# Products without a reader in the waits of TensorE: four normalisations, the first round and the last tail of a six-layer stage

## Chip, cores and metric

One core of a Trainium2 chip runs the whole program. The metric is the device time of one execution in microseconds (us). TensorE does products and transposes, VectorE (DVE) and ScalarE (ACT) read its banks of PSUM, GpSimd (POOL) works on SBUF, and SyncE (SP) issues the transfers. TensorE's clock has two levels, 1.2 and 2.4 GHz; the profile gives the granted one as 0.50 and 1.00.

## The reference

Two transformer layers with adaptive normalisation act on `x` of 4 batches x 512 tokens x 128 features, in float32. Cut to what matters:

```python
x = L0_attn_x
h = _layernorm(x) * (1 + ca) + sa            # adaln, call 0
x = x + ga * _L0_attn_ref(h, ...)            # convolutions, 4 layers of linear attention, feed-forward
h = _layernorm(x) * (1 + cb) + sb            # call 1
x = x + gb * _L0_ffn_ref(h, ...)             # 16 experts, top 4
h = _layernorm(x) * (1 + ca) + sa            # call 2, with layer 1's own ca, sa
x = x + ga * _L1_attn_ref(h, ...)            # causal attention
h = _layernorm(x) * (1 + cb) + sb            # call 3
x = x + gb * _L1_ffn_ref(h, ...)
# _L1_ffn_ref: six times
#   x = attn_layer(shift_tokens(x), Wqkv[i], q_scale[i], k_scale[i], Wo[i]) + x   # 16 heads of 64, window 32
#   x = ffn_layer(shift_tokens(x), ln_g[i], ln_b[i], W1[i], b1[i], W2[i], b2[i]) + x
```

## The kernel before

The stages run one after the other, each in blocks that all engines enter and leave together: setup, convolutions with linear attention, experts, causal attention, and `windowed_layers`. `X` (the running sum) and `H` (the normalised input) hold features on partitions and 2048 tokens along them; each engine works off its own program in order, with semaphores between.

`adaln` (L297) is called at the head of four stages. TensorE transposes the sixteen tiles of 128 tokens of `X` into four banks `psX` (L325). DVE takes the statistics of each (L355, L358), the inverse root for all (`rsqrt`), and the shift (L361). ScalarE scales the tiles of batches 0 and 1 (L342) and DVE those of 2 and 3 (L366) into `yn`. TensorE transposes them back into `psB` in the order of batches 0, 2, 1, 3 (L333), each four tiles waiting for their batch, and ScalarE (L347) and DVE (L371) apply gain and shift into `H`.

`windowed_layers` (L1509) runs 24 rounds: six layers x four batches. A round has 24 units, for each of four token tiles (k) four `P` units (two of queries, two of keys) and two `V` units. A unit is three matmuls with operands split in a high and a low part (L1784) into one of two banks `psP`; before the third and any later unit, TensorE waits until the unit two before has been read (`free`). The squares (`Sq`, L1867), the rotation (`AB`, L1944 to L1952), the norms (`R`, L1957), POOL's root (`Ra`, L81 and L84) and scaling (`nm`, L2054) lead to the transposes `T` (L1793), then scores `S`, softmax, transposes `At` (L1822) and values `Av` (L1840). The output projection `wo0`, `wo1` (L1728) and the tail follow in the bank `psF`, in `mm_tail`: `tr` (L1735, transposes of the shifted sum), `back` (L1739, transposes of the normalised rows), three pairs `g`, `a` (L1750) and `w2` (L1754). Each step of the tail waits for ScalarE, DVE, POOL or a transfer that has read the one before.

The order on each engine is written out by hand in `ORDER`, as words such as `P2.1` with a hyphen for each round that it lags; `turns` runs it. Through the middle of the stage the tail of one round lies between units of later rounds. In the first turn nothing of an earlier round lies between the units, and in the last ones nothing of a later round lies between the steps of the tail. A float32 product of 512 columns is two records of 128x512 in the profile; a transpose is one, and so is each of the three matmuls of a unit.

Of the kernel before, what the change touches and what calls it, by code (L numbers as in the profile page):

```python
# [19 lines left out]
NB, N = 4, 512  # L20
# [4 lines left out]
class Chain:  # L25
# [11 lines left out]
    def wait(self, mark):  # L37
        self.eng.wait_ge(self.sem, self.base + mark)
# [255 lines left out]
            ch.link(dve.tensor_copy(c.band_bf[:, :, :], c.band[:, :, :]))  # L294


def adaln(c, layer, part, loads=None, yn=None):  # L297


    nc, n = c.nc, f"n{layer}{part}_"  # L300
    NT = NB * TILES
    if yn is None:
        yn = c.sb(n + "yn", [128, NT, D])
    stats = c.sb(n + "stats", [128, NT, 6])
    mv = c.sb(n + "mv", [128, NT, 2])
    rs = c.sb(n + "rs", [128, 3, NT])
    shift = c.sb(n + "shift", [128, NT])
    psX = [c.ps(n + f"psX{b}") for b in range(NB)]
    psB = [c.ps(n + f"psB{b}") for b in range(NB)]
    s_tr, s_yn_act, s_yn_dve, s_bk, s_rs, s_ch = c.adaln_sems  # L310
    call = 2 * layer + part
    gain = lambda b: c.mods[:, layer, 3 * part + 1, b:b + 1]
    add = lambda b: c.mods[:, layer, 3 * part, b:b + 1]
    with nc.Block() as block:  # L314
        if loads is not None:
            @block.sync
            def _(sp):
                loads(sp)

        @block.tensor  # L320
        def _(pe):
            for b in range(NB):
                for t in range(TILES):
                    at = b * N + 128 * t
                    last = pe.transpose(psX[b][:, 128 * t:128 * t + 128], c.X[:, at:at + 128], c.ident[:, :])  # L325
                last.then_inc(s_tr, 1)
            for b in (0, 2, 1, 3):
                if b < 2:
                    pe.wait_ge(s_yn_act, call * 2 + b + 1)
                else:  # L330
                    pe.wait_ge(s_yn_dve, call * 2 + b - 1)
                for t in range(TILES):
                    last = pe.transpose(psB[b][:, 128 * t:128 * t + 128], yn[:, b * TILES + t, :], c.ident[:, :])  # L333
                last.then_inc(s_bk, 1)

        @block.scalar
        def _(act):
            act.wait_ge(s_rs, call + 1)
            for b in range(2):
                for t in range(TILES):  # L340
                    k = b * TILES + t
                    last = act.activation(yn[:, k, :], psX[b][:, 128 * t:128 * t + 128], ACT.Identity,  # L342
                                          bias=shift[:, k:k + 1], scale=rs[:, 0, k:k + 1])
                last.then_inc(s_yn_act, 1)
            for b in range(2):
                act.wait_ge(s_bk, call * NB + 2 * b + 1)
                act.activation(c.H[:, b * N:(b + 1) * N], psB[b][:, :], ACT.Identity, bias=add(b), scale=gain(b))  # L347

        @block.vector
        def _(dve):  # L350
            ch = Chain(dve, s_ch, 2 * NT + 9, call)
            for b in range(NB):
                dve.wait_ge(s_tr, call * NB + b + 1)
                for t in range(TILES):
                    mark = ch.inc(dve.bn_stats(stats[:, b * TILES + t, :], psX[b][:, 128 * t:128 * t + 128]))  # L355
            ch.wait(mark)
            for k in range(NT):
                mark = ch.inc(dve.bn_aggr(mv[:, k, :], stats[:, k, :]))  # L358
            ch.wait(mark)
            rsqrt(dve, ch, rs[:, 0, :], mv[:, :, 1], rs[:, 1, :], rs[:, 2, :], 1e-5, ALU.add)  # L360
            dve.scalar_tensor_tensor(out=shift[:, :], in0=mv[:, :, 0], scalar=-1.0, in1=rs[:, 0, :], op0=ALU.mult,  # L361
                                     op1=ALU.mult).then_inc(s_rs, 1)
            for b in range(2, NB):
                for t in range(TILES):
                    k = b * TILES + t
                    last = dve.tensor_scalar(yn[:, k, :], psX[b][:, 128 * t:128 * t + 128], mv[:, k, 0:1],  # L366
                                             rs[:, 0, k:k + 1], ALU.subtract, ALU.mult)
                last.then_inc(s_yn_dve, 1)
            for b in range(2, NB):
                dve.wait_ge(s_bk, call * NB + 2 * (b - 2) + 2)  # L370
                dve.tensor_scalar(c.H[:, b * N:(b + 1) * N], psB[b][:, :], gain(b), add(b), ALU.mult, ALU.add)  # L371
            ch.end()


def convolutions(c, loads):
# [15 lines left out]
    with ExitStack() as inner:  # L391
        outer, c.stage = c.stage, inner
        adaln(c, 0, 0, weights)
        c.stage = outer
# [124 lines left out]
class FeedForwardWeights:  # L519
# [9 lines left out]
    def loads(self, sp):  # L529
        sp.dma_start(self.w1[:, :], self.ins["w_ff0a"]).then_inc(self.sem, 16)  # L530
        sp.dma_start(self.w2[:, :, :], self.ins["w_ff0b"]).then_inc(self.sem, 16)
        sp.dma_start(self.cols[:, :], self.ins["cols_ff0"]).then_inc(self.sem, 16)
# [451 lines left out]
def experts(c):  # L984
# [55 lines left out]
    with ExitStack() as inner:  # L1040
        outer, c.stage = c.stage, inner
        adaln(c, 0, 1, loads)
        c.stage = outer
# [254 lines left out]
def causal_attention(c):  # L1298
# [16 lines left out]
    with ExitStack() as inner:  # L1315
        outer, c.stage = c.stage, inner
        adaln(c, 1, 0, loads)
        c.stage = outer
# [190 lines left out]
def windowed_layers(c, out):  # L1509
# [10 lines left out]
    ROUNDS = DEPTH * NB  # L1520
    QKV = 3 * HEADS * DH
    UP, UR, UV, UE = 24, 16, 2 * TILES, 2 * NBLK
# [7 lines left out]
    w_1 = c.sb("w_1", [D, 2 * FF])  # L1530
# [39 lines left out]
    s = {k: c.sem("w_s_" + k) for k in names}  # L1570
# [32 lines left out]
    psP = [c.ps(f"w_psP{j}") for j in range(2)]  # L1603
# [3 lines left out]
    psF = c.ps("w_psF")  # L1607
# [68 lines left out]
    with nc.Block() as block:  # L1676
        @block.sync
        def _(sp):
# [38 lines left out]
                sp.dma_start(out[:, b * N:(b + 1) * N], c.H[:, b * N:(b + 1) * N]).then_inc(s["xst"], 16)  # L1717
            sp.wait_ge(s["xst"], 32 + 16 * NB)

        def mm_tail(pe, f, r, layer):  # L1720
            if f[:2] == "wo":
                half = int(f[2])
                if half == 0:
                    pe.wait_ge(s["wo"], (layer + 1) * 16)
                    pe.wait_ge(s["ot"], (r + 1) * NBLK)
                    wait(pe, s["out"], r)
                for pair in range(4 * half, 4 * half + 4):
                    last = pe.matmul(psF[:, :], w_o[:, pair, :], oT[:, pair, :], start=(pair == 0),  # L1728
                                     stop=(pair == PAIRS - 1), skip_group_check=True)
                if half == 0:  # L1730
                    return
            elif f == "tr":
                pe.wait_ge(s["xsf"], (r + 1) * 32)
                for t in range(TILES):
                    last = pe.transpose(psF[:, 128 * t:128 * (t + 1)], xsf[:, 128 * t:128 * (t + 1)], c.ident[:, :])  # L1735
            elif f == "back":
                pe.wait_ge(s["yn"], r + 1)
                for t in range(TILES):
                    last = pe.transpose(psF[:, 128 * t:128 * (t + 1)], yn[:, t, :], c.ident[:, :])  # L1739
            elif f[0] in "ga":  # L1740
                k = int(f[1])
                at, m = CH[k]
                if f[0] == "g":
                    pe.wait_ge(s["wf"], (layer + 1) * 48)
                    pe.wait_ge(s["xn"], r + 1)
                    wait(pe, s["hh"], 3 * r + k)
                    at += FF
                else:
                    pe.wait_ge(s["gg"], 3 * r + k + 1)
                last = pe.matmul(psF[0:m, :], w_1[:, at:at + m], xn[:, :], start=True, stop=True)  # L1750
            else:
                pe.wait_ge(s["hh"], 3 * r + 3)
                for k, (at, m) in enumerate(CH):
                    last = pe.matmul(psF[:, :], w_2[0:m, k, :], hh[0:m, k, :], start=(k == 0), stop=(k == 2))  # L1754
            last.then_inc(s["f"], 1)

        @block.tensor
        def _(pe):
# [12 lines left out]
            def step(kind, k, j, r, b, layer):  # L1771
                if kind in "PV":
                    at = j if kind == "P" else 4 + j
                    u = 6 * k + at
                    if u == 0:
                        pe.wait_ge(s["wl"], layer * NB + 6 if layer else 1)
                        pe.wait_ge(s["xl"], r + 1)
                    elif r == 0 and k == 0:
                        pe.wait_ge(s["wl"], at + 1)
# [3 lines left out]
                    for n, (x, w) in enumerate(terms):  # L1783
                        last = pe.matmul(psP[u % 2][:, :], x[r % 2][:, tt], w[:, layer % 2, ww], start=(n == 0),  # L1784
                                         stop=(n == len(terms) - 1))
# [10 lines left out]
                elif kind == "S":  # L1796
# [3 lines left out]
                    for h in range(2):  # L1800
                        rows = slice(64 * h, 64 * h + QB)
                        pe.matmul(psS[:, h, 0:4 * KEYS], c.ident_bf[rows, :], c.band_bf[rows, min(k, 1), :], start=True,  # L1802
                                  stop=False, skip_group_check=True)
                    for g in range(2):
                        for n in range(2):
                            at = QB * (e + 2 * n)
                            slot = KEYS * (2 * g + n)
                            for c4 in range(4):
                                for h in range(2):
# [4 lines left out]
                                                     stop=True, skip_group_check=True)  # L1814
# [10 lines left out]
                elif kind == "Av":  # L1825
# [9 lines left out]
                    for h in range(2):  # L1835
                        for c4 in range(4):
                            for g in range(2):
                                for n in range(2):
# [4 lines left out]
                                                     skip_group_check=True)  # L1843
# [316 lines left out]
```

## Time and profile before

| what | value |
|---|---|
| median of 3 runs | 2385.68 us (2383.3 to 2389.93) |
| the profiled execution | 2394.28 us, span 2392.7 us |
| mean granted clock of TensorE | 0.963 |
| TensorE matmul busy | 2209.9 us (92%), 33332 records |
| DVE, ScalarE, POOL busy | 1786.4 (75%), 1730.1 (72%), 1238.2 us (52%) |
| `windowed_layers`, first unit | starts at 771.31 us |

The chain of work that ended last lies on TensorE for 50% of the span. Busy time of TensorE's matmuls is modelled, since they are pipelined: a record's end lies a little behind the point at which the next can start. The granted clock has to be read beside it, since the same matmul takes twice as long at the lower level.

### The profile page before, as it was taken

The page shows a single profiled execution, that of the slowest core. Times are in us where ns is not written, and L with a number is a line of the kernel's source. Part 1 is how long each engine was busy: PE and PEld are TensorE (multiplying, and loading weights), DVE is VectorE, ACT ScalarE, POOL GpSimd, SP SyncE. Part 2 cuts the span into 40 slices and gives each one's busy share as a digit, 9 for nine tenths or more (in the row PEclk, how much of TensorE's full clock was granted, in tenths as well). Part 3 has the DMA queues.
Part 4 walks back from the last instruction along what each step waited for, and adds up shares of the span by engine and source line. Part 5 has one row for each costly group of instructions (what it writes and reads, how often), then busy time and mean ns, then how long its engine had stood idle before and what let it go on. Part 6 is the DMA issues. An engine that isn't in the chain of part 4 may idle for free.

```text
span 2392.7 us, 82108 instructions
## 1 busy us (share of the span) xinstructions
PE 2209.9 (92%) x33332; PEld 1573.3 (66%) x33332; DVE 1786.4 (75%) x3567; ACT 1730.1 (72%) x3982; POOL 1238.2 (52%) x2002
## 2 busy tenths in 40 slices
PE   6799679999976799999999999999999999999986
PEld 3478358888855566666766666666666676666662
DVE  3477377777777778888888888888888888888851
ACT  2255468888855578888888887887877888878870
POOL 0177010000000677777777777777777777776750
PEclk9899889999997899999999999999999999999996
DMA  2000022211102111112211111111111221111010
GB/s 89 10 1 2 2 96 76 80 64 70 71 2 82 28 51 53 49 49 60 58 51 51 45 53 53 51 47 55 53 51 51 56 61 45 58 53 54 25 40 22
DMA packets 40968, 117.74 MB, mean 49 GB/s; under 512 B 7953, under 2 KB 13393, under 8 KB 37777
## 3 DMA queue, kind: packets, MB, share of 16 engines
q1 hardware_dynamic: 40592, 112.49, 15.9%
q8 instruction: 266, 4.36, 0.8%
q14 instruction: 110, 0.89, 0.1%
HBM read 50.48 MB, written 2.23 MB: 22 GB/s over the span
## 4 chain that ended last, share of the span: by engine, by line
PE 50%; DVE 8%; ACT 5%; issue 3%; POOL 1%; DMA 0%; ACTq 0%; SPq 0%; POOLq 0%; DVEq 0%
PE w_psP L1784 13%; PE w_psT L1793 7%; PE w_psF L1728 7%; PE w_psS L1811 6%; PE w_psO L1840 6%; PE w_psF L1750 4%; PE w_psF L1754 3%; PE w_psT L1822 3%; ACT w_pb L1892 2%; DVE w_nrm L1957 2%; PE w_psS L1802 2%; ACT w_kT L1884 1%; DVE w_psP L1950 1%; DVE w_bb L1949 1%; DVE w_ab L1952 1%
## 5 line engine op out<-in xcount | busy, mean ns | idle before, releaser
L2054 POOL TENSOR_TENSOR w_ab<-w_ab,w_nrm 128x512 f32<-128x512 f32 x384 | 396.4, 1054 | 8.4 <-POOL w_nrm L84 8.4
L1892 ACT ACTIVATE w_pb<-w_psS,w_mx 128x64 f32<-128x64 f32 x1536 | 350.7, 347 | 2.6 <-PE w_psT L1822 1.0
L1784 PE MATMUL w_psP<-w_hi,w_xh 128*128 128x512 f32 x576 | 319.7, 555 | 33.5 <-DVE w_ab L1952 19.2
L2070 POOL TENSOR_TENSOR w_pb<-w_pb,w_sm 128x512 f32<-128x512 f32 x192 | 200.5, 1044 | 222.4 <-DVE w_sm L1970 222.4
L1957 DVE TENSOR_REDUCE w_nrm<-w_sq 128x8 f32<-128x512 f32 x384 | 251.9, 672 | 66.1 <-ACT w_sq L1867 66.1
L2046 POOL TENSOR_TENSOR w_ab<-w_ab,w_bb 128x512 f32<-128x512 f32 x192 | 245.5, 1279 | 87.3 <-DVE w_bb L1945 81.9
L1867 ACT ACTIVATE w_sq<-w_psP 128x512 f32<-128x512 f32 x384 | 235.6, 614 | 74.3 <-PE w_psP L1784 41.3
L1793 PE MATMUL w_psT<-tables_all,w_ab 128*128 128x128 f32 x1536 | 241.4, 280 | 7.3 <-POOL w_ab L2054 1.9
L1197 DVE TENSOR_TENSOR e_glo<-e_hh,e_ghi 128x512 fp32r<-128x512 f32 x256 | 169.5, 686 | 92.9 <-ACT e_ghi L1151 92.8
L1784 PE MATMUL w_psP<-w_lo,w_xh 128*128 128x512 f32 x576 | 229.5, 398 | 0.0
L1784 PE MATMUL w_psP<-w_hi,w_xl 128*128 128x512 f32 x576 | 229.1, 398 | 0.0
L1145 ACT ACTIVATE e_hh<-e_psH,e_cols 128x512 f32<-128x512 f32 x256 | 175.7, 687 | 55.2 <-PE e_psH L1067 54.0
L1793 PEld LDWEIGHTS w_psT<-tables_all,w_ab 128*128 128x128 f32 x1536 | 174.5, 141 | 61.3 <-ACT w_pT L1898 13.6
L1341 POOL MEMSET a_sc<- 128x256 f32 (+2 forms) x6 | 2.9, 525 | 385.2 <-POOLq L314 385.2
L1728 PE MATMUL w_psF<-w_oT,w_o 128*128 128x512 f32 x384 | 172.6, 593 | 0.9 <-DVE H L1997 0.9
L1811 PE MATMUL w_psS<-w_kT,w_qT 64*32 64x64 f32 x12288 | 169.1, 224 | 1.5 <-issue 1.4
L1784 PEld LDWEIGHTS w_psP<-w_hi,w_xh 128*128 128x128 f32 x576 | 109.9, 191 | 89.2 <-issue 49.0
L1750 PE MATMUL w_psF<-w_hh,w 128*128 128x512 f32 (+1 forms) x288 | 155.9, 624 | 7.3 <-ACT w_yn L1916 4.5
L1968 DVE TENSOR_REDUCE w_sm<-w_pb 128x8 f32<-128x512 f32 x192 | 129.9, 677 | 36.8 <-ACT w_pb L1892 36.7
L1944 DVE TENSOR_TENSOR w_ab<-w_psP,w_tabs 128x512 f32<-128x512 f32 x192 | 131.5, 685 | 34.2 <-ACT w_sq L1867 33.5
L1874 ACT ACTIVATE w_v<-w_psP 128x512 f32<-128x512 f32 x96 | 57.4, 598 | 134.4 <-PE w_psP L1784 134.4
L1151 ACT ACTIVATE e_ghi<-e_hh 128x512 fp32r<-128x512 f32 x256 | 154.0, 631 | 0.0
(294 smaller groups left out, 5387.0 us busy)
## 6 DMA issues: line engine op xcount, KB each, us to landing
X<-tables_layer SPq DMA_DIRECT2D x48, 384.0 KB, 3.7
X<-w_v SPq DMA_DIRECT2D x48, 384.0 KB, 3.6
e_gb<-gate_rows SPq DMA_DIRECT2D x16, 1024.0 KB, 4.8
e_raw<-in_w_moe SPq DMA_DIRECT2D x32, 256.0 KB, 5.2
w_raw<-in_w_qkv SPq DMA_DIRECT2D x20, 384.0 KB, 4.0
X<-tables_layer SPq DMA_DIRECT2D x48, 128.0 KB, 3.9
w_o<-in_w_o SPq DMA_DIRECT2D x6, 512.0 KB, 5.6
w_xs<-H SPq DMA_DIRECT2D x24, 128.0 KB, 2.2
```

What stands on the lines that cost most here:

```text
L1145: act.activation(hh[b % 2][:, j, :], psH[j][:, :], ACT.Gelu, bias=b1(e, j)).then_inc(s["hh"], 1)
L1728: last = pe.matmul(psF[:, :], w_o[:, pair, :], oT[:, pair, :], start=(pair == 0), stop=(pair == PAIRS - 1), skip_group_check=True)
L1750: last = pe.matmul(psF[0:m, :], w_1[:, at:at + m], xn[:, :], start=True, stop=True)
L1784: last = pe.matmul(psP[u % 2][:, :], x[r % 2][:, tt], w[:, layer % 2, ww], start=(n == 0), stop=(n == len(terms) - 1))
L1793: last = pe.transpose(psT[:, 128 * q:128 * (q + 1)], ab[:, k % 2, j, 128 * q:128 * (q + 1)], c.ident[:, :])
L1811: last = pe.matmul(psS[QB * c4:QB * c4 + QB, h, slot:slot + KEYS], qT[t % 2][rows, 4 * g + c4, at:at + QB], kT[rows, 4 * g + c4, 128 * t + ...
L1867: act.activation(sq[:, i % 2, :], psP[j % 2][:, :], ACT.Square).then_inc(s["sq"], 1)
L1892: last = act.activation(pb[k % 2][:, n, :], psS[:, j, KEYS * q:KEYS * (q + 1)], ACT.Exp, bias=mx[:, n:n + 1])
L1957: dve.tensor_reduce(nrm[k // 2][:, 0, 8 * (i % 8):8 * (i % 8) + 8], sq[:, i % 2, :].rearrange("p (h d) -> p h d", d=DH), AX_X, ALU.add).th ...
L2046: pool.tensor_tensor(a, a, bb[:, i % 2, :], ALU.add).then_inc(s["ad"], 1)
L2054: pool.tensor_tensor(a, a, nrm[k // 2][:, 1, 8 * (i % 8):8 * (i % 8) + 8].unsqueeze(2).to_broadcast([128, 8, DH]), ALU.mult).then_inc(s["n ...
L2070: pool.tensor_tensor(p, p, sm[k % 2][:, :].unsqueeze(2).to_broadcast([128, PAIRS, KEYS]), ALU.mult).then_inc(s["pn"], 1)
```

## The change

A helper issues products whose result nobody reads, into a bank that is free at that place:

```diff
+def keep_busy(pe, bank, weights, moving, count):
+    for _ in range(count):
+        pe.matmul(bank, weights, moving, start=True, stop=True, skip_group_check=True)
 def adaln(c, layer, part, loads=None, yn=None):
                 last.then_inc(s_tr, 1)
+            keep_busy(pe, psB[3][:, :], c.ident[:, :], c.X[:, 0:N], 5)
             for b in (0, 2, 1, 3):
...
+        WAITS = {"tr": 3, "back": 5, "g": 1, "a": 1, "w2": 1}
+
         def mm_tail(pe, f, r, layer):
+            if r == ROUNDS - 1 and f[:2] != "wo":
+                pe.wait_ge(s["vx"], ROUNDS * UV)
+                keep_busy(pe, psP[0][:, :], c.ident[:, :], w_1[:, 0:N], WAITS[f if f in WAITS else f[0]])
             if f[:2] == "wo":
...
                 if kind in "PV":
                     at = j if kind == "P" else 4 + j
                     u = 6 * k + at
+                    if r == 0:
+                        keep_busy(pe, psF[:, 0:N // 2], c.ident[:, :], c.H[:, 0:N // 2], 1)
                     if u == 0:
```

Each call of `adaln` gets five products of 512 columns between its two sets of transposes. In the last round each step of the tail after the output projection gets products of 512 columns ahead of its own wait: three before `tr`, five before `back`, one before each `g` and `a` and one before `w2`. A wait for the last evacuation of a value unit stands ahead of them. In the first round each of the 24 units gets one product of 256 columns ahead of its wait. All are float32, with the identity as weights.

## Rows read from the trace of the kernel before

**Rows 1.** Equal stretches: length, busy us per engine, granted clock, DMA share, GB/s
```profile
1500.00:1550.00 50.00, 49.60 (x958) 35.13 (x957) 43.51 (x82) 38.19 (x100) 37.51 (x53) 1.00 0.19 51
...
2350.00:2400.00 50.00, 22.56 (x34) 6.77 (x32) 7.08 (x18) 2.83 (x4) 2.38 (x12) 0.64 0.08 27
```
**Rows 2.** Timeline of the third `adaln`: start, us, what, idle before and releaser
```profile
689.23 3.54 PE L325 MATMUL n_psX<-tables_all,X 128*128 128x128 f32 x16 [3.69 <-PEq L1047]
...
697.08 2.91 ACT L342 ACTIVATE n_yn<-n_psX,n_shift,n_rs 128x128 f32<-128x128 f32 x8 [14.52 <-DVE n_shift L361]
...
698.64 3.68 PE L333 MATMUL n_psB<-tables_all,n_yn 128*128 128x128 f32 x16 [5.87 <-ACT n_yn L342]
...
702.35 0.81 DVE L371 TENSOR_SCALAR H<-n_psB,mods 128x512 f32<-128x512 f32 x1 [0.90 <-PE n_psB L333]
```
**Rows 3.** Fine stretches of the third `adaln`
```profile
692.00:694.00 2.00, 0.77 (x5) 0.48 (x3) 1.97 (x12) 0.00 (x0) 0.00 (x0) 0.87 0.00 0
...
700.00:702.00 2.00, 2.00 (x11) 1.91 (x9) 0.81 (x1) 1.15 (x2) 0.00 (x0) 0.50 0.00 0
```
**Rows 4.** Timeline of the first `adaln` (one row) and the fourth
```profile
24.18 3.28 PE L333 MATMUL n_psB<-tables_all,n_yn 128*128 128x128 f32 x16 [5.82 <-ACT n_yn L342]
...
750.32 1.94 PE L325 MATMUL n_psX<-tables_all,X 128*128 128x128 f32 x16 [0.97 <-PEq L1336]
...
759.14 3.68 PE L333 MATMUL n_psB<-tables_all,w_ab 128*128 128x128 f32 x16 [6.88 <-ACT w_ab L342]
```
**Rows 5.** Timeline of TensorE, last two tails
```profile
2325.32 1.12 PE L1750 MATMUL w_psF<-w_hh,w 128*128 128x512 f32 x2
...
2345.98 7.11 PE L1728 MATMUL w_psF<-w_oT,w_o 128*128 128x512 f32 x16 [0.94 <-DVE H L1997]
2356.77 0.65 PE L1735 MATMUL w_psF<-tables_all,w_xsf 128*128 128x128 f32 x4 [3.69 <-DMA w_xsf<-H]
2363.61 1.11 PE L1739 MATMUL w_psF<-tables_all,w_yn 128*128 128x128 f32 x4 [6.18 <-DVE w_yn L1987]
2365.70 2.04 PE L1750 MATMUL w_psF<-w_hh,w 128*128 128x512 f32 x2 [0.98 <-issue]
2368.52 2.08 PE L1750 MATMUL w_psF<-w_hh,w 128*128 128x512 f32 x2 [0.78 <-ACT w_yn L1916]
...
2382.96 5.49 PE L1754 MATMUL w_psF<-w_hh,w 128*128 128x512 f32 x6 [0.84 <-DVE w_hh L1993]
```
**Rows 6.** Fine stretches of the last two tails
```profile
2329.00:2332.00 3.00, 2.30 (x30) 1.44 (x31) 0.75 (x1) 1.57 (x3) 0.24 (x1) 0.82 0.00 0
...
2356.00:2359.00 3.00, 0.65 (x4) 0.42 (x4) 1.27 (x8) 0.00 (x0) 0.14 (x1) 0.87 0.77 277
```
**Rows 7.** Chain of waits in the first round: start, us, what
```profile
777.75 1.53 PE w_psP L1784 x3
...
782.30 1.64 PE w_psP L1784 x6
...
792.39 0.45 POOL w_nrm L81
...
798.20 1.11 PE w_psT L1793 x4
...
807.88 1.60 PE w_psP L1784 x6
...
813.69 0.96 PE w_psP L1784 x3
...
817.66 0.44 POOL w_nrm L81
```
**Rows 8.** Timeline of TensorE in the first round (one) and before a resumption (one)
```profile
794.41 0.80 PE L1784 MATMUL w_psP<-w_hi,w_xh 128*128 128x512 f32 x1 [2.25 <-DVE w_ab L1952]
...
2329.70 1.13 PE L1750 MATMUL w_psF<-w_hh,w 128*128 128x512 f32 x2 [2.13 <-ACT w_yn L1916]
```
**Rows 9.** A fine stretch of the first round
```profile
794.00:798.00 4.00, 2.93 (x6) 1.82 (x6) 0.36 (x1) 1.16 (x2) 3.22 (x9) 0.50 0.02 6
```

## Prediction

> **What bounds the kernel now.** I read four views, in this order. The table of equal stretches comes first. In the steady rounds TensorE works 49.6 of 50 us at a granted clock of 1.00, but in the last stretch only 22.6 us, at 0.64 [rows 1]. So TensorE is the bound in the middle, and nothing that the change adds is there. It adds work only where TensorE stands idle or nearly so: the four calls of `adaln`, the first round and the last tail. There every product between two waits is on the path, and its price depends on which of two clocks (1.2 or 2.4 GHz) is granted. The timeline gives the waits, fine stretches give the clock beside them, and the chain of waits shows for the first round which pieces set the time.
>
> **Price of one product without a reader.** A float32 product of 512 columns is two matmul records. Cold, six records take 5.49 us and two take 2.08 [rows 5], so one more costs 3.41/4 = 0.85 us, a product 1.7. Warm, the pair at 2325.32 takes 1.12 us [rows 5]; at twice the clock a record costs 0.43 and a product 0.85. The 256-column products of the first round cost half: 0.43 warm, 0.85 cold. They have no wait of their own (the wait for `vx` in the last round has long been met), so what is queued behind them on TensorE is late only by the part that outlasts the wait that follows.
>
> **Part A, five products in each `adaln`.** In the third call the first sixteen transposes run 689.23 to 692.77 and TensorE then waits 5.87 us for the scaled rows, to 698.64 [rows 2]. The clock rose at the end of the first transposes (0.87 in 692 to 694), but it is lost again and the second sixteen run at 0.50 [rows 3]. They take 3.68 us [rows 2]; sixteen warm ones took 1.94 [rows 4]. Five warm products need 4.3 us and end at 697.1, inside the wait. If the first 3 us are still cold they need 4.3 + 1.5 = 5.8 us: just inside. All cold would be 5 x 1.7 = 8.5 us, 2.6 over. Of the gain not all is kept, for the transposes wait for ScalarE, which has its second group of rows ready at 697.08 + 2.91 = 699.99 [rows 2]. Half of the transposes follow that, 1.0 us warm, so they end near 701.1 instead of 702.32: 1.2 us. DVE's last pass, 702.35 now [rows 2], follows at once. In the first call the second transposes end at 24.18 + 3.28 = 27.46 [rows 4]; warm they end some 0.9 us earlier by the same pattern (TensorE starts 24.18 for 698.64, so the second rows are there at 25.5 and the end is at 26.6). I take 0.9 for the second call too, the same code behind the same kind of stage. In the fourth the transposes are already warm (1.94) and the wait is 6.88 us [rows 4]: the products end 2.6 us before the rows come, the clock may be lost again in that hole, and I take 0.6 of 1.2. Sum of A: -0.9 - 0.9 - 1.2 - 0.6 = -3.6 us; bounds -4.2 and, where the products run cold and overhang in two calls, +2. What is next late in each call is ScalarE's scaling, which no clock of TensorE moves.
>
> The Trainium skill (TensorE: Matmul & The Clock Gate, Part 4: PE-mode transpose) says that the fast clock doesn't engage for transposes, which don't count as activity in the same way. The trace differs twice: the clock rose after a run of transposes alone [rows 3], and sixteen of them took 1.94 us in place of 3.54 once it was up [rows 2, 4]. By that page part A would gain nothing.
>
> **Part B, the last tail.** After the output projection (ends 2353.09) one dependent step follows the other, and TensorE idles 3.69 us before `tr` and 6.18 before `back` [rows 5]. The clock is 1.00 at first and is lost by 2359 (0.87 in 2356 to 2359) [rows 6], and everything behind runs cold. Now three products (2.6 us) stand before `tr`, ending at 2355.7 under a start at 2356.77; five (4.3 us) follow its transposes and end at 2361.5 under 2363.61. Before each of the six `g` and `a` products and before `w2` stands one. TensorE is idle between a pair's end and the next start for 0.78 to 0.98 us [rows 5]; a pair's end in the record lies 0.25 us behind the point from which the next can issue, so 1.04 us or more are free and a warm filler of 0.85 fits. A cold pair's end lies 0.4 behind (2.08 less 1.7), and a cold filler overhangs the 1.2 us by some 0.5.
> Gains if the clock is kept: six pairs at 2.08 - 1.12 = 0.96, 5.8 us; `w2` from 5.49 to 1.12 + 4 x 0.43 = 2.84, 2.65 us; `back` from 1.11 to the 0.65 of the warm `tr` [rows 5], 0.45. Together 8.9 us, all on the path, since each step waits for the one before. Against it: 2.1 us stay unfilled before `back`. A hole of 2.13 us behind small products [rows 8] was enough for the clock to fall just after work had resumed at 2329.70 (0.82 in 2329 to 2332) [rows 6]. I give that six chances in ten. It then costs one cold pair and one overhanging filler, some 1.7 us, and the dense work brings the clock back. So B is -8.9 + 0.6 x 1.7 = -7.9; bounds -8.9 and -6.
>
> **Part C, 24 short products in the first round.** The chain [rows 7] is a ping-pong of TensorE, ScalarE and DVE over two banks, and then POOL's root (792.39, 817.66). A unit on it costs 1.53 us cold (777.75) and 0.96 warm (813.69). Where TensorE waits for a bank the filler is under the wait (the 2.25 us before 794.41 [rows 8] hides one whole). It is on the path where units follow each other without a wait: between the two at 782.30 (+0.43), between the transposes at 798.20 and the unit behind them, and twice around 807.88 (+0.86). What it can bring: the unit at 777.75 warm (-0.57), and at 798.20 transposes of 1.11 at 0.65 with a warm unit (-0.46 - 0.57 + 0.43 = -0.6). If the clock holds: 0.43 + 0.86 - 0.57 - 0.6 = +0.1. If it is lost as now (the unit at 777.75 is cold [rows 7], 0.50 in 794 to 798 [rows 9]), the filler at 798.20 costs 0.85: 0.43 + 0.85 + 0.86, and of the cold 0.85 before the second unit of all I take 0.3, since DVE is still at work on the first: +2.4. One filler in a wait of 2.25 us leaves most of it empty, so I stand nearer to the second: +1.5. Bounds: -1.2, if ScalarE and DVE had room for all of it, and 24 x 0.43 = 10.3 if no filler were hidden. A delay here goes on to the end, since TensorE becomes the bound soon after.
>
> **Sum.** -3.6 - 7.9 + 1.5 = -10.0 us. The profiled execution took 2394.28 us (span 2392.7 and 1.6 around it), 0.36% above the median of 2385.68; 2384.3 scaled to the median is 2375.7 us.
>
> **Rivals.**
> 1. The clock is lost in the hole before `back` and again among the steps of the last tail, and the first round pays its cold price. For it: the steps now run cold to the end, with 0.8 to 1.0 us idle behind each pair [rows 1, 5], so steady work with such gaps didn't bring the clock back; against it: with fillers the gaps are closed. B is then -4, C +2.4, A -2.6: -4 us, 2381.5.
> 2. Transposes gain nothing from the first products, as if A did no more than fill: A is 0, the rest stands: -6.5 us, 2379.2. Against it speak the 1.94 us [rows 4]. This is what the page on the clock gate makes of it.
> 3. Slower: products that nobody reads, with the identity as weights, don't hold the clock, and every one runs cold. Then each `adaln` is 2.6 us late (10.4 in four), before `back` 8.5 us of fillers end at about 2365.7, 2.1 late, seven fillers overhang by 0.5 (3.5), and the first round pays 0.85 for the four on its path: +3.4. In all 10.4 + 2.1 + 3.5 + 3.4, some +19.4 us, 2405. It decides as soon as the products of `adaln` are cold to the end. Against it: ordinary float32 products brought the clock up before (1.00 behind the output projection, in the transposes at 2356.77 that took 0.65) [rows 5]; for it only that no product with these operands is in the trace.
> 4. The clock is kept in all three places: A -4.2, B -8.9, C -1: -14 us, 2371.6.
>
> **How the numbers follow.** Forecast 0.55, rival 1 0.17, rival 2 0.10, rival 3 0.05, rival 4 0.13. The forecast's own width comes from where the clock's changes fall, which no row fixes: and it may move in the other stages too; the three runs of before span 6.6 us. So the range goes from rival 4's 2370 to past rival 1, 2384. About 0.3% (7.2 us) is what a measurement of this kernel can tell from no change. Faster than 2378.5: 0.78 of the forecast's 0.55, all of rival 4, half of rival 2 and a fifth of rival 1, 0.64. Slower than 2392.8: rival 3 and little else, 0.06. Within: 0.30.
>
> **What would show it.** Right for A: the second sixteen transposes of each `adaln` at a clock near 1.00, and DVE's last pass 0.9 to 1.2 us earlier from the call's start. For B: the stretch from the output projection to the last product shorter by 7 to 9 us, pairs of 1.1 us, `w2` of 2.8. For C: the first root of POOL on the second half (817.66) within 2.5 us later from the start of the first unit. Wrong would be: second transposes that start later than their rows are ready, `g` pairs at 2.0 us, or a first round that is over 3 us longer.

## The result, and the profile after

| | before | changed |
|---|---|---|
| median, 7 executions each | 2385.68 us | 2374.3 us (2373.48 to 2382.99) |
| ratio | | 0.996, 95% interval 0.9948 to 0.9972 |
| the profiled execution, span | 2394.28, 2392.7 us | 2373.48, 2371.9 us |
| mean granted clock | 0.963 | 0.980 |

Faster by 11.4 us in the medians, 9.5 by the ratio; the forecast was 10.0 us and 2375.7. The two profiled executions differ by 20.8 us, twice as much. Before's is slower than all seven of its timed executions (2382.31 to 2389.93) and the changed kernel's is its fastest, so the traces have to be read stretch by stretch and not by their ends. With line numbers moved by 7 (`adaln`) to 15 (behind `mm_tail`), the added products are on L301.

Third `adaln`, timeline of the changed kernel (start, us, what, idle before and its releaser), answering [rows 2]:

```profile
684.48 3.65 PE L332 MATMUL n_psX<-tables_all,X 128*128 128x128 f32 x16 [3.69 <-PEq L1055]
...
687.92 5.50 PE L301 MATMUL n_psB<-X,tables_all 128*128 128x512 f32 x10
...
692.39 2.90 ACT L350 ACTIVATE n_yn<-n_psX,n_shift,n_rs 128x128 f32<-128x128 f32 x8 [14.58 <-DVE n_shift L369]
693.95 1.10 PE L341 MATMUL n_psB<-tables_all,n_yn 128*128 128x128 f32 x8 [0.53 <-ACT n_yn L350]
...
695.34 1.09 PE L341 MATMUL n_psB<-tables_all,n_yn 128*128 128x128 f32 x8 [0.30 <-ACT n_yn L350]
696.47 0.81 DVE L379 TENSOR_SCALAR H<-n_psB,mods 128x512 f32<-128x512 f32 x1 [0.58 <-PE n_psB L341]
```

The ten records take 5.50 us, partly cold, and end half a us ahead of the rows. The second transposes now run in two groups, between them the wait for ScalarE. DVE's last pass starts 11.99 us after the first transpose; it was 13.12 [rows 2].

Fine stretches of the same call (length, busy us of TensorE, its weight load, DVE, ScalarE, POOL, granted clock, DMA share, GB/s), answering [rows 3]:

```profile
690.00:692.00 2.00, 2.00 (x6) 0.79 (x5) 1.69 (x13) 0.00 (x0) 0.00 (x0) 1.00 0.00 0
...
695.00:697.00 2.00, 1.14 (x9) 0.86 (x8) 1.33 (x2) 1.74 (x3) 0.00 (x0) 1.00 0.00 0
```

The last tail, timeline of the changed kernel, answering [rows 5]:

```profile
2344.70 0.66 PE L1748 MATMUL w_psF<-tables_all,w_xsf 128*128 128x128 f32 x4 [1.13 <-DMA w_xsf<-H]
2345.19 4.46 PE L301 MATMUL w_psP<-w,tables_all 128*128 128x512 f32 x10
2351.51 0.66 PE L1752 MATMUL w_psF<-tables_all,w_yn 128*128 128x128 f32 x4 [1.86 <-DVE w_yn L2002]
2352.01 1.02 PE L301 MATMUL w_psP<-w,tables_all 128*128 128x512 f32 x2
2353.14 1.10 PE L1763 MATMUL w_psF<-w_hh,w 128*128 128x512 f32 x2
2354.08 1.02 PE L301 MATMUL w_psP<-w,tables_all 128*128 128x512 f32 x2
2355.02 1.13 PE L1763 MATMUL w_psF<-w_hh,w 128*128 128x512 f32 x2
...
2364.78 2.85 PE L1767 MATMUL w_psF<-w_hh,w 128*128 128x512 f32 x6
```

Every pair takes 1.06 to 1.13 us, as at 2325.32 before. The fillers cost nothing here: from the start of the first `g` to that of its `a` it is 1.88 us, which is a warm pair (1.10) and the wait of 0.78 that stood there before [rows 5]; it was 2.82. The clock stays up across the unfilled 1.86 us, answering [rows 6]:

```profile
2347.00:2350.00 3.00, 2.65 (x7) 0.86 (x5) 0.00 (x0) 0.00 (x0) 2.11 (x11) 1.00 0.00 0
2350.00:2353.00 3.00, 1.49 (x6) 0.69 (x6) 1.37 (x4) 0.73 (x1) 0.05 (x1) 1.00 0.00 0
```

The chain of waits in the first round of the changed kernel, answering [rows 7]:

```profile
764.90 1.62 PE w_psP L1799 x3
...
775.58 0.93 PE w_psP L1799 x3
...
785.55 0.45 POOL w_nrm L81
...
791.34 0.66 PE w_psT L1808 x4
...
802.07 0.70 PE w_psP L1799 x3
```

The first unit is still cold (1.62 us, as it was); the later ones and the transposes are warm. The fillers themselves are 9.6% of the chain between 765 and 815: what the clock gives, they take.

Where the 20.8 us between the two traces lie:

| stretch | before | changed | difference |
|---|---|---|---|
| `adaln` 1: first transpose to the next stage's first matmul | 15.09 | 14.29 | -0.80 |
| `adaln` 2 | 18.09 | 17.21 | -0.88 |
| `adaln` 3 | 14.23 | 13.11 | -1.12 |
| `adaln` 4, to the first unit | 20.99 | 20.48 | -0.51 |
| first unit to POOL's second root | 46.35 | 46.42 | +0.07 |
| last output projection to the end | 46.72 | 38.01 | -8.71 |
| the tail before the last one (second half of its projection to the last projection) | 51.89 | 46.54 | -5.35 |
| all else | | | -3.5 |

The last two rows are places that the change doesn't touch (the row above them is the last tail). In the trace of before the second last tail lost its clock just after the wait of 2.13 us [rows 6, 8], so that the pair right behind it still took 1.13 us and the one after that 2.00:

```profile
2333.26 2.00 PE L1750 MATMUL w_psF<-w_hh,w 128*85 128x512 f32 x2
```

In that of the changed kernel it didn't, though the wait is nearly as long:

```profile
2323.51 1.12 PE L1763 MATMUL w_psF<-w_hh,w 128*128 128x512 f32 x2 [2.05 <-ACT w_yn L1931]
...
2326.07 1.09 PE L1763 MATMUL w_psF<-w_hh,w 128*85 128x512 f32 x2
```

### The profile page after: what moved, and what is told of

It is laid out like the page before. It is cut to its first block, busy times and chain, and to the rows that moved or that the text cites. A ratio compares the mean times of both kernels' runs of the same rounds, so it can differ in the third digit from the quotient of the medians.

```text
span 2371.9 us, 82344 instructions
## 1 busy us (share of the span) xinstructions
PE 2225.4 (94%) x33450; PEld 1582.3 (67%) x33450; DVE 1786.2 (75%) x3567; ACT 1727.5 (73%) x3982; POOL 1235.4 (52%) x2002
## 4 chain that ended last, share of the span: by engine, by line
PE 51%; DVE 7%; ACT 5%; issue 3%; POOL 1%; DMA 0%; ACTq 0%; SPq 0%; POOLq 0%; DVEq 0%
PE w_psP L1799 13%; PE w_psT L1808 7%; PE w_psF L1741 7%; PE w_psS L1826 6%; PE w_psO L1855 6%; PE w_psF L1763 4%; PE w_psT L1837 3%; PE w_psF L1767 3%; ACT w_pb L1907 2%; PE w_psS L1817 2%; DVE w_nrm L1972 2%; ACT w_kT L1899 1%; DVE w_psP L1965 1%; DVE w_bb L1964 1%; DVE w_ab L1967 1%
## 5 line engine op out<-in xcount | busy, mean ns | idle before, releaser
L1976 DVE TENSOR_REDUCE w_mx<-w_psS 128x8 f32<-128x512 f32 x192 | 131.6, 685 | 30.7 <-PE w_psS L1826 30.4
L1826 PEld LDWEIGHTS w_psS<-w_kT,w_qT 64*32 64x32 f32 x12288 | 136.2, 105 | 26.9 <-issue 3.7
```

The costliest lines, as they stand in the source:

```text
L1826: last = pe.matmul(psS[QB * c4:QB * c4 + QB, h, slot:slot + KEYS], qT[t % 2][rows, 4 * g + c4, at:at + QB], kT[rows, 4 * g + c4, 128 * t + ...
```

## The experiments

Each kernel is the changed one with the edit named. A stretch is measured in the kernel's own profiled execution, one for each kernel; ratios are of all its executions against the kernel before on the same chip. There before had a median of 2386.9 us (for the three parts alone and the whole again), 2386.7 (long waits only, short waits only, transposes, second last tail) and 2387.8 (wider hole, doubled first round, the two fuller kernels).

**The three parts alone.** Parts B and C undone:

```diff
-                keep_busy(pe, psP[0][:, :], c.ident[:, :], w_1[:, 0:N], WAITS[f if f in WAITS else f[0]])
-                        keep_busy(pe, psF[:, 0:N // 2], c.ident[:, :], c.H[:, 0:N // 2], 1)
```

> Part A alone (the two other parts undone). Theory of the terms: the four calls of adaln give 0.8, 0.9, 1.1 and 0.5 us, measured from the first transpose of each call to the first matmul behind it (first call 15.1 us before), about -3.3 us in all, 0.14%, below what the times can tell. In the calls one to three the second sixteen transposes run at the high clock, in two groups of 1.1 us. Rival (transposes gain nothing from the clock and do not hold it): the second transposes stay at 3.3 to 3.7 us and no call is shorter. Rival (chance): more than 3.3 us of the difference in time lies outside the four calls, at places where the cold stretches fell otherwise.

The calls took 14.29, 17.22, 13.10 and 20.48 us, so 0.8, 0.9, 1.1 and 0.5 shorter, 3.3 together. Ratio 0.998 (0.9969 to 0.9991), 5.8 us in the medians: more than the calls show, but the interval (2.1 to 7.4 us) holds their 3.3. Where the other 2.5 us lie was not found. The rival that transposes gain nothing falls by the calls.

Parts A and C undone:

```diff
-            keep_busy(pe, psB[3][:, :], c.ident[:, :], c.X[:, 0:N], 5)
-                        keep_busy(pe, psF[:, 0:N // 2], c.ident[:, :], c.H[:, 0:N // 2], 1)
```

> Part B alone. Theory of the terms: from the start of the last output projection (the group of 16 records on L1728's line) to the end of the span 46.7 us become 38.0 us, -8.7, if the clock outlasts the unfilled 2 us before the transposes of the normalised rows; 39.5 to 40.5 if it falls there. Ratio about 0.9963. Rival (the clock is lost in that hole and not regained): pairs of 2.0 us and 43 us or more from the projection to the end.

The stretch from the last output projection to the end took 37.97 us, -8.75. Ratio 0.9963 (0.9951 to 0.9976), 10.2 us in the medians. The whole gain of the change is of this size, and the clock again outlasted the hole.

Parts A and B undone:

```diff
-            keep_busy(pe, psB[3][:, :], c.ident[:, :], c.X[:, 0:N], 5)
-                keep_busy(pe, psP[0][:, :], c.ident[:, :], w_1[:, 0:N], WAITS[f if f in WAITS else f[0]])
```

> Part C alone. Theory after the comparison of the two traces: nothing gained, 0 to -1 us between the first unit and POOL's second root of the first round (46.35 us before), because the warm units give back what the fillers take. As forecast before: +1.5 us. If the fillers are on the path: +2.4 or more. The time of the whole is the same within 0.15% in all cases.

First unit to second root 47.67 us. That is within what kernels without these products show for it (45.5 to 47.7 in nine traces), so the trace doesn't settle it. The times do, just: ratio 1.001 (1.0001 to 1.0018), so 0.2 to 4.3 us slower, 1.5 in the medians. The fillers did not hold the clock throughout in this trace. It was lost again about 24 us after the first unit, and there the transposes, the filler and the unit behind it ran cold:

```profile
798.46 1.11 PE w_psT L1804 x4
799.58 0.85 PE w_psF L301 x2
800.43 1.28 PE w_psP L1795 x3
```

> The changed kernel itself, on the same chip as its three parts. If the parts do not act on each other: the sum of their differences, about -11 us. If part of the difference of the first comparison was chance in where the cold stretches fell (the second last tail was cold before and warm after, 5.3 us): this one falls in two groups of times some 5 to 7 us apart, depending on whether the second last tail keeps its clock.

Ratio 0.9962 (0.9948 to 0.9976), median 2376.56. Calls 14.28, 17.22, 13.10, 20.52; first round 46.38; last tail 38.02: the same as in the first comparison within 0.05 us. The tail before the last took 52.88 us this time, which is 6.3 of the 8.0 us by which this trace's span (2379.9) is longer than the first. Its seven executions fall into 2372.4 to 2376.6 and 2381.5 to 2381.9, as those of the first comparison fell into 2373.5 to 2374.3 and 2379.0 to 2383.0. The medians of the parts add up to -14.4 and the whole gave -10.4; by the ratios it is -11.2 and -9.1, well inside the intervals. Whether the parts act on each other can't be told from this.

**Which fillers of the tail matter.** Part B alone, without those of the short waits:

```diff
-        WAITS = {"tr": 3, "back": 5, "g": 1, "a": 1, "w2": 1}
+        WAITS = {"tr": 3, "back": 5, "g": 0, "a": 0, "w2": 0}
```

> Part B without the fillers of the short waits: three products before tr, five before back, none before g, a and w2. Measured from the last output projection to the end of the span (46.7 us before, 38.0 with all fillers). If the short waits of 0.8 us let the clock fall once more: the first one or two pairs are warm (1.1 us), the others cold (2.0), 42 to 45 us. Rival (the clock once kept stays through the short waits): all pairs at 1.1, 38.0 us, and the eight fillers of the steps are for nothing.

46.62 us: 0.1 us gained, and nothing on the first pair. Ratio 0.9992 (0.9981 to 1.0003).

```profile
2351.43 3.60 PE L301 MATMUL w_psP<-w,tables_all 128*128 128x512 f32 x8
2356.90 0.66 PE L1751 MATMUL w_psF<-tables_all,w_yn 128*128 128x128 f32 x4 [1.86 <-DVE w_yn L1999]
2358.68 2.05 PE L1762 MATMUL w_psF<-w_hh,w 128*128 128x512 f32 x2 [1.13 <-ACT w_hh L1922]
2361.60 2.04 PE L1762 MATMUL w_psF<-w_hh,w 128*128 128x512 f32 x2 [0.87 <-ACT w_yn L1928]
```

The transposes are warm, and 1.1 us later the first pair is cold, with no wait over 1.9 us in between. The sixteen records gain 0.45 us on `back`. The first pair starts only 0.31 us earlier behind it than before, and from each of the three `g` to its `a` it is 0.09 to 0.10 us longer than before, so of the gain 0.1 us is left. This kernel keeps the wait for `vx` ahead of every step; whether that is what the steps pay for was not tested. Here the fillers in the long waits were worth only what stands right behind them.

Part B alone, only those of the short waits:

```diff
-        WAITS = {"tr": 3, "back": 5, "g": 1, "a": 1, "w2": 1}
+        WAITS = {"tr": 0, "back": 0, "g": 1, "a": 1, "w2": 1}
```

> Part B without the fillers of the two long waits: one product before each g and a and before w2. back runs cold (1.1 us). If steady work brings the clock back: the first one to three pairs are cold with a filler that overhangs by 0.5, the rest warm, 40 to 42 us from the projection to the end. Rival (work with fillers does not bring it back): seven cold fillers overhang, 46.7 + 3.5 = 50 us, slower than before.

39.90 us, -6.8 of the -8.7. Ratio 0.9968 (0.9955 to 0.9982).

```profile
2362.97 1.08 PE L1751 MATMUL w_psF<-tables_all,w_yn 128*128 128x128 f32 x4 [6.25 <-DVE w_yn L1999]
2363.84 1.92 PE L301 MATMUL w_psP<-w,tables_all 128*128 128x512 f32 x2
2365.55 1.92 PE L1762 MATMUL w_psF<-w_hh,w 128*128 128x512 f32 x2
2367.26 1.25 PE L301 MATMUL w_psP<-w,tables_all 128*128 128x512 f32 x2
2368.35 1.02 PE L1762 MATMUL w_psF<-w_hh,w 128*128 128x512 f32 x2
```

Cold transposes, one cold filler and one cold pair, and the clock is back, without any filler of the long waits: TensorE without a break brought it up, where pairs with gaps of 0.8 to 1.0 us had not in 20 us [rows 5]. So seven fillers carry 6.8 us, and the eight ahead of them add 1.9 where the seven are there and 0.1 where they are not.

**How wide a hole the clock outlasts.** Part B alone, three products before `back` in place of five:

```diff
-        WAITS = {"tr": 3, "back": 5, "g": 1, "a": 1, "w2": 1}
+        WAITS = {"tr": 3, "back": 3, "g": 1, "a": 1, "w2": 1}
```

> Part B alone with three products before back in place of five: the hole before back's transposes is 3.6 us in place of 1.9. If that is enough for the clock to fall (as the forecast feared for the 1.9): 39.5 to 40.5 us from the last projection to the end, the steps bringing it back as they did without any filler of the long waits (39.9). If it still holds: 38.0 and the last two products before back are for nothing.

```profile
2348.05 2.74 PE L301 MATMUL w_psP<-w,tables_all 128*128 128x512 f32 x6
2354.39 0.66 PE L1751 MATMUL w_psF<-tables_all,w_yn 128*128 128x128 f32 x4 [3.61 <-DVE w_yn L1999]
2354.88 1.36 PE L301 MATMUL w_psP<-w,tables_all 128*128 128x512 f32 x2
2356.04 2.03 PE L1762 MATMUL w_psF<-w_hh,w 128*128 128x512 f32 x2
2357.86 1.52 PE L301 MATMUL w_psP<-w,tables_all 128*128 128x512 f32 x2
2359.22 1.02 PE L1762 MATMUL w_psF<-w_hh,w 128*128 128x512 f32 x2
```

With 3.61 us of hole the clock fell 1 us after the start of the transposes (at 2355.4) and was back after one pair: 39.14 us, 1.1 more than with five products. Ratio 0.9955 (0.9941 to 0.9970). After a hole of 1.86 us the clock held in all three traces that had fillers behind it, and was lost in the one that had none, 1.3 us after the start of the transposes. By these few traces the fillers behind the hole count as well as its width.

**Do transposes count?** Part A alone, with 40 transposes in place of the five products:

```diff
-            keep_busy(pe, psB[3][:, :], c.ident[:, :], c.X[:, 0:N], 5)
+            for n in range(40):
+                pe.transpose(psB[3][:, 128 * (n % 4):128 * (n % 4) + 128], c.X[:, 128 * (n % 4):128 * (n % 4) + 128], c.ident[:, :])
```

> Part A with 40 transposes of 128 columns in place of the five products, in all four calls; the same columns at the same clock where TensorE streams one column of a transpose as fast as one of a record of a product, else other lengths. If transposes count for the clock as products do: the second sixteen transposes of calls one to three run in two groups of 1.1 us and the calls are 0.8 to 1.1 us shorter. Rival (the Trainium skill, TensorE: Matmul & The Clock Gate, Part 4): the clock stays low and the second transposes take 3.3 to 3.7 us as before.

```profile
681.70 3.65 PE L332 MATMUL n_psX<-tables_all,X 128*128 128x128 f32 x16 [3.69 <-PEq L1056]
685.14 5.32 PE L335 MATMUL n_psB<-tables_all,X 128*128 128x128 f32 x40
691.17 1.09 PE L342 MATMUL n_psB<-tables_all,n_yn 128*128 128x128 f32 x8 [0.71 <-ACT n_yn L351]
```

The clock rises while they run (columns as in the stretches above):

```profile
684.00:686.00 2.00, 2.00 (x12) 2.00 (x11) 2.00 (x11) 0.00 (x0) 0.00 (x0) 0.50 0.00 0
688.00:690.00 2.00, 2.00 (x21) 2.00 (x20) 1.76 (x10) 0.39 (x2) 0.00 (x0) 1.00 0.00 0
```

The 40 transposes took 5.32 us where ten records of products took 5.50, and the calls 14.24, 17.22, 13.11 and 20.68 us, where products gave 14.29, 17.22, 13.10 and 20.48. The ratio of 0.999 (0.9975 to 1.0006) can't tell 3 us. In this kernel transposes bring the clock up and hold it as products do, and gain from it. The Trainium skill (TensorE: Matmul & The Clock Gate, Part 4: PE-mode transpose) says that the fast clock doesn't engage for transposes. These float32 transposes don't agree with it: the clock stood at 0.50 when they began and at 1.00 before they ended, with nothing else on TensorE.

**The second last tail.** None of the three parts, and two products there:

```diff
+            if r == ROUNDS - 2 and f == "a1":
+                pe.wait_ge(s["vx"], ROUNDS * UV)
+                keep_busy(pe, psP[0][:, :], c.ident[:, :], w_1[:, 0:N], 2)
```

> None of the change's three parts; only two products ahead of the wait of 2.1 us in the second last tail (step a1 of the round before the last, 2327.6 to 2329.7 before). There the trace of before lost its clock for 13.7 us and the traces of the changed kernel once did and once did not. Theory: from the second output projection of the round before the last (2294.09 before) to the last one (2345.98) 51.9 us become 46.5, always; a gain of 5 us in those executions that lose the clock there, some 2 to 4 us in the median, and less spread. Rival (the clock is lost a few us later all the same): 51 to 52 us as before and no gain.

The clock held across the place (the pair behind the two products took 1.13 us, the next two 1.09). The stretch took 48.83 us against 51.89; it had lost its clock for some 3 us earlier, before the fillers. But the ratio is 0.9991 (0.9979 to 1.0002): 0.8 us in the medians where I expected 2 to 4. Without such a filler the stretch took 45.6 to 48.8 us in six traces and 51.5 to 53.4 in five; with it 45.6, 47.6 and 48.8 in three. That the filler takes away the long ones fits these, but three short ones in a row would come about once in six times by chance (6/11 cubed), and the times don't show it. This stays open.

**The price of the first round's products.** Part C alone, two ahead of each unit in place of one:

```diff
-                        keep_busy(pe, psF[:, 0:N // 2], c.ident[:, :], c.H[:, 0:N // 2], 1)
+                        keep_busy(pe, psF[:, 0:N // 2], c.ident[:, :], c.H[:, 0:N // 2], 2)
```

> Part C alone with two products of 256 columns ahead of each unit in place of one (0.85 us warm in place of 0.43). If the fillers of the units that follow each other without a wait are on the path: some 2.5 us more from the first unit to POOL's second root than with one (46.4 to 47.7 us), and 2 to 4 us more in the whole. If ScalarE, DVE and POOL hide them: as with one.

The stretch from the first unit (768.52) to the second root took 48.96 us, longer than in all kernels with one or none:

```profile
817.48 0.76 POOL L81 TENSOR_SCALAR w_nrm<-w_nrm 128x64 f32<-128x64 f32 x2 [1.48 <-DVE w_nrm L1968]
```

Ratio 1.0018 (1.0008 to 1.0029), 3.9 us slower in the medians, against 1.5 with one. The products that follow a unit without a wait are on the path.

The granted clock of this stretch, read from all traces, tells what a product costs there and what it gives:

| products ahead of each unit | mean granted clock, first unit to second root | us |
|---|---|---|
| none (nine traces) | 0.65; 0.68 twice; 0.74; 0.78 three times; 0.82 twice | 47.73; 47.58 twice; 46.79; 46.25 to 46.35; 45.49 twice |
| one (four traces) | 0.90; 0.92; 0.96 twice | 47.67; 46.99; 46.42 and 46.38 |
| two | 0.97 | 48.96 |

Without products the stretch gets shorter as the clock gets higher. The products do raise the clock, yet at 0.96 the stretch is no shorter than without them at 0.78. From one product to two, at nearly the same clock, it grows by 2.5 us, and the medians by 2.4. 21 of a round's 24 products lie in this stretch. So I estimate the price of one round of products at some 2.5 us, of which the clock gives a part back; these are single traces, and where behind the stretch the rest arises was not located.

**Fuller, and without the first round.** The holes that the traces showed are filled, all three parts kept:

```diff
-            keep_busy(pe, psB[3][:, :], c.ident[:, :], c.X[:, 0:N], 5)
+            keep_busy(pe, psB[3][:, :], c.ident[:, :], c.X[:, 0:N], 7 if call == 3 else 5)
-        WAITS = {"tr": 3, "back": 5, "g": 1, "a": 1, "w2": 1}
+        WAITS = {"tr": 4, "back": 7, "g": 1, "a": 1, "w2": 1}
+            if r == ROUNDS - 2 and f == "a1":
+                pe.wait_ge(s["vx"], ROUNDS * UV)
+                keep_busy(pe, psP[0][:, :], c.ident[:, :], w_1[:, 0:N], 2)
```

> All three parts, and the holes that were left filled as far as the traces allow: seven products in the fourth adaln (its hole is 2.6 us), four before tr (hole 1.1), seven before back (hole 1.9), and two before a1 of the round before the last. Theory: the tail stays at 38.0 us, or a few tenths less; the fourth call 0.4 us shorter than with five; the second last tail never loses its clock (5 us in the executions that lost it): a median some 2 us below the changed kernel's, 2373 to 2375, with less spread. Rival (the holes left did no harm): as the changed kernel, 2374 to 2377.

Fourth call 19.80 us in place of 20.5, last tail 38.03, as before. Median 2375.56, ratio 0.9942 (0.9929 to 0.9955); its executions lie between 2374.1 and 2379.6. The fourth call's second transposes, which fell back to 1.8 us for their second half with five products, are warm:

```profile
748.22 6.17 PE L301 MATMUL n_psB<-X,tables_all 128*128 128x512 f32 x14
755.26 1.09 PE L341 MATMUL n_psB<-tables_all,w_ab 128*128 128x128 f32 x8 [0.87 <-ACT w_ab L350]
756.66 1.09 PE L341 MATMUL n_psB<-tables_all,w_ab 128*128 128x128 f32 x8 [0.30 <-ACT w_ab L350]
```

The same kernel without the first round's products:

```diff
-                        keep_busy(pe, psF[:, 0:N // 2], c.ident[:, :], c.H[:, 0:N // 2], 1)
```

> As the run before without the 24 products of the first round. If the first round's products are worth nothing or cost 1.5 us, as their own run said (ratio 1.001): 0 to 2 us faster than that kernel. If they gain by holding the clock when the others are there too: slower than it by 0.5 us or more.

Median 2373.59 us (2370.1 to 2376.4), ratio 0.9935 (0.9923 to 0.9948), 2.0 us below the one with them, though the two intervals overlap. This kernel has the lowest median of the study.

## Why the prediction was right, point by point

**Part A (-3.6).** Measured -0.8, -0.9, -1.1, -0.5, sum -3.3 in the first comparison, and within 0.1 us the same in two more traces. The other seven traces without these products show that the one that I reckoned from had rather short calls: the mean of all eight is 15.4, 18.2, 14.1 and 21.0 us, and against it the sum is -3.6. The working held: the second transposes gain only the half that ScalarE leaves them. That the products stay inside the wait was right too; even with a cold beginning they ended 0.53 us ahead in the third call.

**Part B (-7.9).** The gains worked out to -8.9; measured -8.7 to -8.75 in three traces. `w2` 2.85 us for 2.84, pairs 1.06 to 1.13 for 1.12. Oversized was the deduction of 1.0 us: the clock lost in the hole before `back`, six chances in ten. It wasn't lost once in three traces. The row that I leaned on was a hole of 2.13 us behind small products; here it was 1.86 between dense ones. But the hole alone doesn't decide: with the same 1.86 us and no fillers behind it the clock was lost. Had it been lost here, the price would have been 1.1 us by the wider hole, not 1.7, since the fillers behind bring it back after one pair.

**Part C (+1.5).** In the times +1.5 (0.2 to 4.3), and +3.9 with twice the dose. I stood between +0.1 for a clock that holds and +2.4 for one that is lost again with a filler at 0.85 us. Both occurred: in the changed kernel's two traces the clock held (1.00 from the third unit to 812.9 in the first), in that of part C alone it was lost as forecast, with the filler at 0.85 us behind cold transposes. First unit to second root is +0.1 in the first comparison; alone it can't show more, for without products it moves by 2.2 us with the clock that the execution happens to get. That the time came out between the two cases, at +1.5, is partly luck, and with 0.2 to 4.3 it fits either.

**The sum (-10.0).** Measured -11.4 and -10.4 us in the medians of two comparisons, -9.5 and -9.1 by the ratios. The terms as measured in the traces and, for C, in the times add up to -3.3 - 8.7 + 1.5 = -10.5 us: the 0.8 us that B was short is partly made up by the 0.3 that A was over, so the nearness of the total is in part luck. The profiled execution that I reckoned from was 8.6 us above the median, and some of what it showed isn't found in every execution: a second last tail gone cold, 5.4 us, as in five of the eleven traces without a filler there. Scaling to the median alone would not have helped had a part of the change stood there.

**Rivals.** The first (clock lost among the steps) fell: pairs of 1.1 us with fillers between them keep it. Its mechanism is real, though: without those fillers the clock was lost there. The second (transposes gain nothing) fell by the 40 transposes and by the calls. The third, slower, fell: products by the identity hold the clock. The fourth (everything kept, -14) came nearest for B; its -4.2 for A and its -1 for C were too hopeful. (The second's terms add up to -6.4, not -6.5.)

## What to carry to other kernels

In this chain of dependent steps the clock was lost and stayed lost through seven steps with waits of only 0.8 to 1.0 us between them. One unread product in each short wait was worth more than many in the long waits: 6.8 us from seven, 0.1 from the long waits' eight alone. A filler has to be shorter than the wait that follows it at the clock that it keeps, and where the order has units without a wait between them it costs its time, as in the first round, whatever it does for the clock. Before trusting one profiled execution of such a kernel, compare stretches over several: a place that no edit touched took 45.6 us in one and 53.4 in another.

## What the runs showed of the hardware that I had not expected

The clock comes back fast when TensorE has no gap at all. With fillers in the short waits only, it stood at 0.50 in 2363 to 2366 and at 1.00 from 2369, after cold transposes, one cold filler and one cold pair without a break; seven steps with gaps of 0.8 to 1.0 us stayed cold to the end [rows 5]. With fillers in the long waits only, it was lost 1.3 us after the start of the transposes at 2356.90, and no wait in the ten us before had been longer than 1.86. And 40 transposes of 128 columns do the same as ten records of 512: 5.32 us against 5.50, with the same effect on the clock.
